# The fourth low part of an attention matrix moved from GpSimd to VectorE, in a four-layer graph network

## The chip, the cores and the metric

One core of a Trainium2 chip runs the kernel. The metric is the device time of one execution in microseconds (us). Three executions of the kernel before give a median of 1292.86 us (1292.32 to 1294.38).

## The reference

The input is 16 graphs of 512 nodes with 256 features, and one 512x512 matrix of edge weights for each graph. Four different graph layers follow one another; each adds its result to its input and normalizes the rows:

```python
x = _layernorm(x + _L0_gnn_ref(x, adj, W1, b1, W2, b2, W3, b3))   # three graph convolutions
x = _layernorm(x + _L1_gnn_ref(x, adj, W, a))                     # graph attention
x = _layernorm(x + _L2_gnn_ref(x, adj, W))                        # mean over neighbours, then a product
x = _layernorm(x + _L3_gnn_ref(x, adj, Wp, bp, C))                # tanh attention with 8 heads
```

The change lies in the second of them:

```python
Wh = jnp.einsum('bsi,io->bso', hidden_state, W)
e = Wh @ a[:OUT_F, :] + jnp.swapaxes(Wh @ a[OUT_F:, :], 1, 2)
attention = jnp.where(adjacent_matrix > 0.5, jax.nn.leaky_relu(e, negative_slope=0.2), NEG_INF)
attention = jax.nn.softmax(attention, axis=1)
h_prime = jnp.einsum('bst,bto->bso', attention, Wh)
return jax.nn.elu(h_prime)
```

## The kernel before, in words

**Numbers in two parts.** TensorE gets each fp32 operand as a high part (rounded by the write, names with H) and a low part (the number less its high part, names with L). A product is three matmuls: high by high, high by low, low by high (`product`, L791). So for nearly every operand ScalarE writes the high part with a copy, and another engine then writes the low part with one subtraction: VectorE by the helper `low` (L596) for operands that come out of PSUM, GpSimd for two that lie in SBUF.

**Tiles.** P = 128 rows; a graph is T = 4 blocks of 128 rows. A 512x512 matrix is four tiles of 128x512.

**The order of the work** is written out by hand. For each engine `ORDER` lists the steps of one turn of the loop; `walk` goes through this list once for each turn, and a step `3.pL0` in turn b works on graph b + 3 (nothing is done where there is no such graph). So four or five graphs are in flight, and each engine does its steps strictly in the listed order, waiting on semaphores for what the others make.

**The steps around the change**, for one graph:

- `e0` to `e3` on ScalarE (L486): the exponential of the masked scores, in tile `E`, with the sums of the rows in `ssum`.
- `p0` to `p3` on ScalarE (L491): the high part `pH` of the four tiles of `E`. In the list of ScalarE `p3` stands apart from the other three: `... 3.e3 2.vT0 2.vT1 3.wv0 3.p3 3.wv1 4.r0.0 2.Xp0 ...`
- `pL0` to `pL3` on GpSimd (L377): the low part, `pL = E - pH`. It is written over `E`. Behind them in GpSimd's list comes `3.whole0`, which overwrites the memory of `pH` (tile `mask` lies there) and so waits for TensorE's `at1` of the graph before.
- `rs` on VectorE (L657): the reciprocal of `ssum`.
- `wv0`, `wv1`: the values x1 times the reciprocal, high part on ScalarE (`wvH`, L499), low part on VectorE (`wvL`, L663), four instructions of 128x256.
- `at0`, `at1` on TensorE: the product of `wv` and `p`, 12 matmuls of 128x512 each. They wait for `wvL` and for all four tiles of `pL`.

In between each engine also works on the graph before, one layer further on: `vT0`, `vT1` turn the normalized rows `x3` on TensorE (L808), ScalarE copies the high part `zH` (L468), VectorE makes the low part `zL` (L596), and `Xp0`, `Xp1` on TensorE multiply them by `wp` (12 matmuls, the first one is `PS<-zH,wpH`). TensorE's list has here `... 4.bc 5.a0.0 5.a0.1 3.vT0 3.vT1 5.w0.0 5.w0.1 3.Xp0 3.Xp1`, and then from its start `3.at0 2.Xc0 ...` (its numbers are one higher at the end of a turn, since its turn begins elsewhere). `w0.0` and `w0.1` (`PS<-xTH,wH`, 12 matmuls) belong to a later graph and need nothing of these.

`n3.0`, `n3.1` and `n4.0`, `n4.1` are the normalizations behind the third and the fourth layer: statistics on VectorE (`stats`, `mv`), the rest on GpSimd (`veps`, `nmean`, `rstd`, `x`, L337 to L345). `T1` (L955) is TensorE's last step of the fourth layer.

Of the kernel before, what the change touches and what calls it, by code (L numbers as in the profile page):

```python
# [7 lines left out]
ALU = mybir.AluOpType  # L8
# [12 lines left out]
        3.LX 0.out 4.LA  # L21
    """,
    "gpsimd": """
        2.mask3 1.n3.0 1.n3.1 2.pL0 2.pL1 2.pL2 2.pL3 3.whole0 3.xb 3.whole1 3.whole2 3.mask0 3.mask1 2.n2.0
        2.n2.1 2.af0 3.whole3 2.af1 3.mask2 3.n1.0 2.af2 3.n1.1 2.af3 1.n4.0 1.n4.1 4.xs0 4.xs1
    """,
    "scalar": """
# [7 lines left out]
        1.Xc0 2.rdeg 3.s1.0 1.S0.0 1.S0.1 3.s1.1 2.y1 1.S1.0 1.S1.1 3.h1.0 2.er0 2.at0 1.S2.0 1.S2.1 2.n2.0  # L35
        3.h1.1 2.er1 1.Xc1 1.S3.0 2.at1 1.S3.1 2.n2.1 3.s2.0 3.s2.1 1.S4.0 1.S4.1 3.a2.0 1.S5.0 1.S5.1 1.T0
        2.zT0 1.S6.0 1.S6.1 3.n1.0 2.zT1 3.a2.1 1.S7.0 1.S7.1 3.n1.1 3.d0 2.G0 2.G1 1.T1 1.n4.0 3.d1 1.n4.1 2.u0
        2.ag0 2.n3.0 4.aT0 4.aT1 4.aT2 4.aT3 2.u1 3.m0 3.m1 2.ag1 3.m2 2.n3.1 4.g0.0 3.m3 4.g0.1 3.rs 2.vT0
        2.vT1 3.wv0 3.wv1 2.Xl0 4.h0.0 4.h0.1 2.Xl1 3.y0
    """,  # L40
    "tensor": """
# [86 lines left out]
def build(nc, x, adj, W1, b1, W2, b2, W3, b3, gatW, gata, sageW, Wp, bp, C, out):  # L128
# [7 lines left out]
    with ExitStack() as ctx:  # L136
        def sb(name, shape, dt=fp32):
            return ctx.enter_context(nc.sbuf_tensor(name, shape, dt))

        def sem(name):  # L140
            return ctx.enter_context(nc.semaphore(name))

        def signal(name, per, by=1):
            return Signal(sem(name), per, by)
# [17 lines left out]
        pH, pL = sb("pH", [P, T, N], f32r), sb("pL", [P, T, N], f32r)  # L162
        mask = nc.alloc_sbuf_tensor_at("mask", [P, T, N], fp32, offset=p_at)
        E = nc.alloc_sbuf_tensor_at("E", [P, T, N], fp32, offset=p_at + T * N * 4)
# [66 lines left out]
        act_z, act_e, act_p = signal("act_z", 4), signal("act_e", 4), signal("act_p", 4)  # L231
# [11 lines left out]
        dve_mv = {i: signal(f"dve_mv{i}", 2) for i in "1234"}  # L243
        dve_d = signal("dve_d", 2)
        dve_m, dve_rs, dve_wv = (signal(f"dve_{n}", m) for n, m in (("m", 4), ("rs", 1), ("wv", 2)))
        dve_er, dve_at = signal("dve_er", 2), signal("dve_at", 2)
        dve_rd0, dve_rdeg = signal("dve_rd0", 1), signal("dve_rdeg", 1)
        dve_G, dve_u, dve_ag = signal("dve_G", 2), signal("dve_u", 2), signal("dve_ag", 2)
# [1 line left out]

        pool_xs = signal("pool_xs", 2)
        pool_xb, pool_whole, pool_mask = (signal(f"pool_{n}", m) for n, m in (("xb", 1), ("whole", 4), ("mask", 4)))
        pool_pL, pool_af = signal("pool_pL", 4), signal("pool_af", 4)
        pool_veps = {i: signal(f"pool_veps{i}", 2) for i in "1234"}
        pool_nmean = {i: signal(f"pool_nmean{i}", 2) for i in "1234"}
        pool_rstd = {i: signal(f"pool_rstd{i}", 2) for i in "1234"}
# [20 lines left out]
        def f32(ap):  # L277
            return ap.bitcast(fp32)
# [268 lines left out]
        def _(dve):  # L547
            done = [0]

            def split(hi, lo, whole):  # L550
# [4 lines left out]
                done[0] += 1  # L555

            def prepare(step):

                spare = bank("PV0")
# [47 lines left out]
            def step(name, b):  # L607
# [40 lines left out]
                elif name[0] == "m":  # L648
                    t = int(name[1])
# [2 lines left out]
                    dve.wait_ge(pool_mask.sem, pool_mask.at(b, t))  # L652
                    dve.tensor_tensor_reduce(out=e, in0=e, in1=mask[:, t, :], scale=-1.0, scalar=3.0e38, op0=ALU.add,
                                             op1=ALU.min, accum_out=nmax[:, t:t + 1]).then_inc(dve_m.sem, 1)
                elif name == "rs":
                    dve.wait_ge(act_e.sem, act_e.at(b, 3))
                    dve.reciprocal(rsum[:], ssum[:]).then_inc(dve_rs.sem, 1)  # L657
                elif name[:2] == "wv":
                    q = int(name[2])
                    dve.wait_ge(act_wv.sem, act_wv.at(b, q))  # L660
                    for j in range(2):
                        t = 2 * q + j
# [33 lines left out]
                elif name[0] == "u":  # L696
# [4 lines left out]
                    for j in range(2):  # L701
                        t = 2 * q + j
# [43 lines left out]
                if b == 0:  # L746
                    prepare(name)

            walk("vector", step, B)

        @block.tensor
        def _(pe):
            def prepare(step):

                spare = bank("PV0")
# [42 lines left out]
            def free(unit, b):  # L798

                for readers in BANK[unit][1:]:  # L800
                    who, i, back = next((r for r in readers if 0 <= b - r[2] < B), (None, 0, 0))
                    if who is not None:
                        pe.wait_ge(last_read[who].sem, last_read[who].at(b - back, i))
# [25 lines left out]
            def step(name, b):  # L829
# [40 lines left out]
                elif name[:2] == "at":  # L870
                    h = int(name[2])
                    pe.wait_ge(dve_wv.sem, dve_wv.at(b, 1))
                    pe.wait_ge(pool_pL.sem, pool_pL.at(b, 3))
                    free(name, b)
                    product(bank(name), [((tile(wvH, t, h), tile(wvL, t, h)), (pH[:, t, :], pL[:, t, :])) for t in tt])\
                        .then_inc(pe_at.sem, 1)
# [82 lines left out]

            pe.wait_ge(zeroed, 4)  # L960
            walk("tensor", step, B)


# [20 lines left out]
```

## Time and profile before

| what | value |
|---|---|
| median of three executions | 1292.86 us |
| the profiled execution's own time | 1292.68 us |
| its span | 1290.9 us |
| mean granted TensorE clock | 0.974 of full speed |
| TensorE matmul busy | 1178.8 us, 91% |
| VectorE busy | 973.0 us, 75% |
| ScalarE busy | 830.2 us, 64% |
| GpSimd busy | 747.1 us, 58% |
| DMA | 37.05 MB, 29 GB/s |

PE is TensorE's matmul row, DVE VectorE, ACT ScalarE, POOL GpSimd. The span begins with the first recorded instruction. Matmuls are pipelined, so a row for one overlaps the next by a little; the busy time of PE is therefore no measure of how near it is to its peak, but a stretch without idle time in front of any of its instructions is one in which nothing held it up.

### The profile page before, as it was taken

The page shows a single profiled execution, that of the slowest core. Times are in us where ns is not written, and L with a number is a line of the kernel's source. Part 1 is how long each engine was busy: PE and PEld are TensorE (multiplying, and loading weights), DVE is VectorE, ACT ScalarE, POOL GpSimd, SP SyncE. Part 2 cuts the span into 40 slices and gives each one's busy share as a digit, 9 for nine tenths or more (in the row PEclk, how much of TensorE's full clock was granted, in tenths as well). Part 3 has the DMA queues.
Part 4 walks back from the last instruction along what each step waited for, and adds up shares of the span by engine and source line. Part 5 has one row for each costly group of instructions (what it writes and reads, how often), then busy time and mean ns, then how long its engine had stood idle before and what let it go on. Part 6 is the DMA issues. An engine that isn't in the chain of part 4 may idle for free.

```text
span 1290.9 us, 23221 instructions
## 1 busy us (share of the span) xinstructions
PE 1178.8 (91%) x8502; PEld 912.4 (71%) x8502; DVE 973.0 (75%) x1924; ACT 830.2 (64%) x1409; POOL 747.1 (58%) x952
## 2 busy tenths in 40 slices
PE   6688999999999999999999999999999999996854
PEld 5578778777777777777776867777786777774531
DVE  3457787887878788787878778787878878785845
ACT  2264767676676767677577767767676766765634
POOL 5147565684756567575656658475556747564321
PEclk8889999999999999999999999999999999997978
DMA  4101010020201001020101101020100202000000
GB/s 111 49 1 50 1 37 31 1 66 1 67 1 50 18 25 42 1 67 1 50 18 34 34 1 66 1 67 1 43 25 1 66 1 67 1 1 17 2 17 17
DMA packets 30768, 37.05 MB, mean 29 GB/s; under 512 B 4672, under 2 KB 22208, under 8 KB 30656
## 3 DMA queue, kind: packets, MB, share of 16 engines
q1 hardware_dynamic: 30656, 35.56, 8.7%
q8 instruction: 69, 1.13, 0.4%
q14 instruction: 43, 0.35, 0.1%
HBM read 27.17 MB, written 8.39 MB: 28 GB/s over the span
## 4 chain that ended last, share of the span: by engine, by line
PE 70%; POOL 18%; DVE 5%; issue 4%; ACT 1%; DMA 1%; POOLq 0%; SPq 0%; DVEq 0%; ACTq 0%
PE PS L791 47%; PE PS L947 9%; PE PS L934 9%; POOL x L345 6%; POOL rstd L340 4%; PE PS L808 3%; POOL sL L355 3%; POOL mask L372 2%; DVE attn L735 2%; POOL veps L337 1%; POOL nmean L338 1%; PE PS L955 1%; DVE stats L600 1%; PE PS L921 1%; DVE x L741 1%
## 5 line engine op out<-in xcount | busy, mean ns | idle before, releaser
L735 DVE TENSOR_TENSOR attn<-PS,adjF 128x1024 f32<-128x1024 f32 x256 | 302.1, 1217 | 34.6 <-PE PS L934 34.3
L536 ACT ACTIVATE attn<-attn 128x1024 f32<-128x1024 f32 x256 | 263.6, 1054 | 95.2 <-DVE attn L735 93.7
L367 POOL TENSOR_TENSOR mask<-adjH,adjL 128x512 f32<-128x512 f32 x64 | 82.7, 1305 | 188.3 <-PE PS L791 188.2
L337 POOL TENSOR_SCALAR veps<-mv 128x2 f32<-128x2 f32 x128 | 32.3, 252 | 230.2 <-DVE mv L604 222.0
L345 POOL TENSOR_SCALAR x<-x,nmean,rstd 128x256 f32<-128x256 f32 x256 | 142.4, 564 | 23.8 <-POOL rstd L340 23.8
L947 PE MATMUL PS<-attn,A 128*32 128x512 f32 x1024 | 134.1, 607 | 4.3 <-ACT attn L536 3.9
L596 DVE TENSOR_TENSOR xTL<-PS,xTH 128x512 fp32r<-128x512 f32 x96 | 65.7, 685 | 89.9 <-ACT xTH L452 62.5
L372 POOL TENSOR_SCALAR mask<-mask 128x512 f32<-128x512 f32 x64 | 124.2, 1941 | 5.6
L791 PE MATMUL PS<-adjH,sH 128*128 128x512 f32 x256 | 105.7, 413 | 15.6 <-DVE adjL L596 14.1
L384 POOL TENSOR_TENSOR adjF<-adjH,adjL 128x512 f32<-128x512 f32 x64 | 83.0, 1297 | 52.9 <-DVE attn L735 52.8
L791 PE MATMUL PS<-adjH,sL 128*128 128x512 f32 x256 | 101.2, 395 | 0.0
L791 PE MATMUL PS<-adjL,sH 128*128 128x512 f32 x256 | 101.0, 394 | 0.0
L600 DVE BATCH_NORM_STATS2 stats<-x 128x6 f32<-128x256 f32 x256 | 95.5, 415 | 1.3
L340 POOL TENSOR_TENSOR rstd<-veps,mhalf 128x2 f32<-128x2 f32 x128 | 96.0, 750 | 0.0
L934 PEld LDWEIGHTS PS<-XcH,XpH 32*128 32x128 f32 x512 | 24.7, 181 | 95.7 <-issue 59.5
L377 POOL TENSOR_TENSOR pL<-E,pH 128x512 fp32r<-128x512 f32 x64 | 84.2, 1349 | 4.9 <-ACT pH L491 4.9
L447 ACT ACTIVATE PS<-PS,bias 128x512 f32<-128x512 f32 x64 | 42.5, 664 | 65.7 <-PE PS L791 65.7
L791 PE MATMUL PS<-wH,xTH 128*128 128x256 f32 x256 | 76.7, 299 | 6.8 <-DVE xTL L596 6.8
L934 PE MATMUL PS<-XcH,XpH 32*128 32x512 f32 x512 | 64.8, 495 | 14.7 <-DVE attn L735 12.9
L791 PE MATMUL PS<-sH,adjH 128*128 128x256 f32 x256 | 75.4, 295 | 3.0 <-DVE sL L596 3.0
L791 PE MATMUL PS<-sgH,zH 128*128 128x256 f32 x256 | 76.7, 299 | 0.4 <-DVE zL L596 0.4
L791 PEld LDWEIGHTS PS<-adjH,sH 128*128 128x128 f32 x256 | 48.8, 191 | 38.4 <-POOL sL L355 17.7
(147 smaller groups left out, 3722.5 us busy)
## 6 DMA issues: line engine op xcount, KB each, us to landing
adjN<-in_adj SPq DMA_DIRECT2D x16, 1024.0 KB, 5.5
x<-in_x SPq DMA_DIRECT2D x16, 512.0 KB, 3.9
out<-x SPq DMA_DIRECT2D x16, 512.0 KB, 2.9
raw<-in_L_gnn_W SPq DMA_DIRECT2D x4, 256.0 KB, 6.8
raw<-in_L_gnn_W SPq DMA_DIRECT2D x1, 512.0 KB, 4.8
raw<-in_L_gnn_Wp SPq DMA_DIRECT2D x2, 128.0 KB, 5.2
bias<-in_L_gnn_b SPq DMA_DIRECT2D x1, 128.0 KB, 4.5
raw<-in_L_gnn_C SPq DMA_DIRECT2D x8, 4.0 KB, 1.6
```

Source lines behind the costliest of these rows:

```text
L340: pool.tensor_tensor(rstd[i][:, half], veps[i][:, half], mhalf[:, half], ALU.pow)\
L345: last = pool.tensor_scalar(dst[:, t, :], src[:, t, :], nmean[i][:, t:t + 1], rstd[i][:, t:t + 1], ALU.add, ALU.mult)
L367: pool.tensor_tensor(mask[:, m, :], f32(adjH[p][:, m, :]), f32(adjL[p][:, m, :]), ALU.add)\
L372: pool.tensor_scalar(mask[:, m, :], mask[:, m, :], 0.5, NEG_INF, ALU.is_le, ALU.mult)\
L377: pool.tensor_tensor(pL[:, t, :], E[:, t, :], f32(pH[:, t, :]), ALU.subtract)\
L384: pool.tensor_tensor(adjF[:, m, :], f32(adjH[p][:, m, :]), f32(adjL[p][:, m, :]), ALU.add)\
L536: act.activation(a[:], a[:], ACT.Tanh).then_inc(act_S.sem, 1)
L600: last = dve.bn_stats(stats[i][:, t, :], rows[:, t, :])
L735: dve.tensor_tensor(attn[(2 * i + j) % 4][:], PS[:, first:first + 2, :], adjF[:, m:m + 1, :].broadcast_to([P, 2, N]), ALU.mult).then_inc(d ...
L791: last = pe.matmul(dst, a, c, start=(i == 0), stop=(i == n - 1))
L934: last = pe.matmul(PS[:, first + r, :], a[rows, g, m * P:(m + 1) * P], c[rows, g, :], start=(c is XcH and a is XpH), stop=(a is XpL))
L947: last = pe.matmul(bank(f"PV{g}")[r * DH:(r + 1) * DH, :], XpN[:, m, f0:f0 + DH], attn[(2 * i + r // 2) % 4][:, r % 2, :], start=(m == 0), ...
```

## The change

In both lists of steps one entry moves: GpSimd no longer does `2.pL3` (it keeps `pL0` to `pL2`), and VectorE does `3.pL3` between `3.rs` and `2.vT0` (the leading numbers differ because the lists begin at other places; it is the same graph for `rs` and `pL3`, and the one before for `vT0`). The subtraction is the same, a tile of 128x512 with both inputs and the output in SBUF. `at0` and `at1` now wait for the third low part of GpSimd and for that of VectorE.

```diff
     "gpsimd": """
-        2.mask3 1.n3.0 1.n3.1 2.pL0 2.pL1 2.pL2 2.pL3 3.whole0 3.xb 3.whole1 3.whole2 3.mask0 3.mask1 2.n2.0
+        2.mask3 1.n3.0 1.n3.1 2.pL0 2.pL1 2.pL2 3.whole0 3.xb 3.whole1 3.whole2 3.mask0 3.mask1 2.n2.0
...
-        2.ag0 2.n3.0 4.aT0 4.aT1 4.aT2 4.aT3 2.u1 3.m0 3.m1 2.ag1 3.m2 2.n3.1 4.g0.0 3.m3 4.g0.1 3.rs 2.vT0
+        2.ag0 2.n3.0 4.aT0 4.aT1 4.aT2 4.aT3 2.u1 3.m0 3.m1 2.ag1 3.m2 2.n3.1 4.g0.0 3.m3 4.g0.1 3.rs 3.pL3 2.vT0
...
+        dve_pL = signal("dve_pL", 1)
...
-        pool_pL, pool_af = signal("pool_pL", 4), signal("pool_af", 4)
+        pool_pL, pool_af = signal("pool_pL", 3), signal("pool_af", 4)
...
+                elif name[:2] == "pL":
+                    t = int(name[2])
+                    dve.wait_ge(act_p.sem, act_p.at(b, t))
+                    dve.tensor_tensor(pL[:, t, :], E[:, t, :], f32(pH[:, t, :]), ALU.subtract).then_inc(dve_pL.sem, 1)
...
-                    pe.wait_ge(pool_pL.sem, pool_pL.at(b, 3))
+                    pe.wait_ge(pool_pL.sem, pool_pL.at(b, 2))
+                    pe.wait_ge(dve_pL.sem, dve_pL.at(b, 0))
```

VectorE's instructions around the reciprocal, in a turn in the middle of the program, before (each row is one instruction or a run of like ones: line, operation, output<-inputs, size, and the semaphores that it waits for, named after the engine and the step that raise them):

```order
L596 TENSOR_TENSOR xTL<-PS,xTH 128x512 [waits act_g0]
L657 RECIPROCAL rsum<-ssum 128x4 [waits act_e]
L596 TENSOR_TENSOR zL<-PS,zH 128x512 [waits act_vT] x2
L663 SCALAR_TENSOR_TENSOR wvL<-x,rsum,wvH 128x256 [waits act_wv]
L663 SCALAR_TENSOR_TENSOR wvL<-x,rsum,wvH 128x256
```

And with the change, at the same place (the line numbers are higher by the added lines):

```order
L597 TENSOR_TENSOR xTL<-PS,xTH 128x512 [waits act_g0]
L662 RECIPROCAL rsum<-ssum 128x4 [waits act_e]
L659 TENSOR_TENSOR pL<-E,pH 128x512 [waits act_p]
L597 TENSOR_TENSOR zL<-PS,zH 128x512 [waits act_vT] x2
L668 SCALAR_TENSOR_TENSOR wvL<-x,rsum,wvH 128x256 [waits act_wv]
L668 SCALAR_TENSOR_TENSOR wvL<-x,rsum,wvH 128x256
```

The subtraction, with its wait for ScalarE's `p3`, now stands ahead of both `zL` and of all of `wvL`.

ScalarE's order is not changed; this is where it makes what that instruction waits for:

```order
L486 ACTIVATE E,ssum<-E,nmax 128x512 [waits dve_m]
L468 ACTIVATE zH<-PS 128x512 [waits pe_vT] x2
L499 ACTIVATE wvH<-x,rsum 128x256 [waits pe_at,dve_rs]
L499 ACTIVATE wvH<-x,rsum 128x256
L491 ACTIVATE pH<-E 128x512 [waits act_e]
L499 ACTIVATE wvH<-x,rsum 128x256 [waits pe_at,dve_rs]
```

The fourth `pH` stands behind both copies `zH` and the first two `wvH`.

## Rows read from the trace of the kernel before

**Rows 1.** The page, part 4: the chain that ended last, shares by engine

```profile
PE 70%; POOL 18%; DVE 5%; issue 4%; ACT 1%; DMA 1%; POOLq 0%; SPq 0%; DVEq 0%; ACTq 0%
```

**Rows 2.** The chain in order of time, one turn: start us, us, engine and line

```profile
637.03 0.45 PE PS L955 x4
...
653.45 1.11 POOL x L345 x2
...
654.60 1.09 PE PS L808 x8
...
711.16 0.45 PE PS L955 x4
```

**Rows 3.** Busy us (x instructions) of PE, PEld, DVE, ACT, POOL; then PEclk, DMA, GB/s

```profile
662.00:714.00 52.00, 51.99 (x414) 38.62 (x413) 41.45 (x77) 34.13 (x53) 27.93 (x34) 1.00 0.10 31
```

**Rows 4.** VectorE in order of time: start us, us, instruction, [idle before <- ended by]

```profile
655.08 0.18 DVE L657 RECIPROCAL rsum<-ssum 128x4 f32<-128x4 f32 x1
655.92 1.29 DVE L596 TENSOR_TENSOR zL<-PS,zH 128x512 fp32r<-128x512 f32 x2 [0.66 <-ACT zH L468]
657.21 3.60 DVE L663 SCALAR_TENSOR_TENSOR wvL<-x,rsum,wvH 128x256 fp32r<-128x256 f32 x4
```

**Rows 5.** TensorE at the same place: the last of w0, the first of Xp, at0

```profile
658.05 0.39 PE L791 MATMUL PS<-xTH,wL 128*128 128x512 f32 x1
658.28 0.39 PE L791 MATMUL PS<-zH,wpH 128*128 128x512 f32 x1
...
661.00 0.40 PE L791 MATMUL PS<-pH,wvH 128*128 128x512 f32 x1
```

**Rows 6.** ScalarE at the same place

```profile
656.26 0.91 ACT L499 ACTIVATE wvH<-x,rsum 128x256 fp32r<-128x256 f32 x2
657.06 0.63 ACT L491 ACTIVATE pH<-E 128x512 fp32r<-128x512 f32 x1
```

**Rows 7.** GpSimd at the same place

```profile
654.51 5.22 POOL L377 TENSOR_TENSOR pL<-E,pH 128x512 fp32r<-128x512 f32 x4
672.32 1.29 POOL L367 TENSOR_TENSOR mask<-adjH,adjL 128x512 f32<-128x512 f32 x1 [12.59 <-PE PS L791]
```

**Rows 8.** The third low part and the first wvL, each alone

```profile
657.00 1.30 POOL L377 TENSOR_TENSOR pL<-E,pH 128x512 fp32r<-128x512 f32 x1
657.21 1.38 DVE L663 SCALAR_TENSOR_TENSOR wvL<-x,rsum,wvH 128x256 fp32r<-128x256 f32 x1
```

**Rows 9.** A VectorE subtraction of the same form, early: GpSimd idle, then working

```profile
12.76 0.69 DVE L554 TENSOR_TENSOR wL<-raw,wH 128x512 fp32r<-128x512 f32 x1
...
21.31 1.48 POOL L367 TENSOR_TENSOR mask<-adjH,adjL 128x512 f32<-128x512 f32 x1
...
21.67 1.66 DVE L554 TENSOR_TENSOR wL<-raw,wH 128x512 fp32r<-128x512 f32 x1
```

**Rows 10.** The last turn that has a pL3: ScalarE, VectorE, TensorE

```profile
1176.25 0.61 ACT L491 ACTIVATE pH<-E 128x512 fp32r<-128x512 f32 x1
...
1175.59 0.69 DVE L596 TENSOR_TENSOR zL<-PS,zH 128x512 fp32r<-128x512 f32 x1 [0.16 <-ACT zH L468]
...
1176.42 0.77 PE L791 MATMUL PS<-zH,wpH 128*128 128x512 f32 x1 [1.50 <-DVE zL L596]
```

**Rows 11.** TensorE's two other waits in the turn, ahead of a0.0 and of vT0

```profile
647.70 0.47 PE L791 MATMUL PS<-adjH,sH 128*128 128x512 f32 x1 [0.86 <-DVE adjL L596]
...
654.60 0.33 PE L808 MATMUL PS<-ident,x 128*128 128x128 f32 x1 [1.19 <-POOL x L345]
```

**Rows 12.** Two idle times of TensorE early in the program

```profile
77.01 0.50 PE L791 MATMUL PS<-xTH,wH 128*128 128x512 f32 x1 [1.92 <-DVE xTL L596]
...
104.88 0.36 PE L791 MATMUL PS<-sH,adjH 128*128 128x256 f32 x1 [1.50 <-DVE sL L596]
```

**Rows 13.** The granted clock behind the first of them (PEclk is the third value from the right)

```profile
77.00:78.00 1.00, 0.99 (x4) 0.81 (x5) 0.97 (x3) 0.92 (x3) 0.49 (x1) 0.87 0.00 0
78.00:81.00 3.00, 3.00 (x9) 2.32 (x8) 2.95 (x5) 1.30 (x3) 1.29 (x1) 0.50 0.00 0
```

## The prediction

> **What bounds the kernel now.** I read the chain that ended last first: 70% of it is TensorE, 18% GpSimd [rows 1]. That leaves two ways in which moving work from GpSimd to VectorE could matter, so the second view is the chain in order of time. Of 16 turns, those in the middle are alike to a few hundredths of a microsecond. One turn goes from `T1` at 637.03 to `T1` at 711.16, 74.13 us [rows 2]. It has two pieces. From `T1` the chain goes over VectorE's statistics to GpSimd (the normalization `n4`, `xs`, one mask, the normalization `n3`) and comes back to TensorE with the turning of `x3` at 654.60: 17.6 us, which ends with GpSimd's `x` (653.45 and 1.11 us). From there to the next `T1` it is TensorE alone. The third view, busy time by stretch, shows how tight that piece is: between 662 and 714 us TensorE is busy 51.99 of 52.00 us [rows 3]. Nothing in it can take up a delay, and a later `T1` starts the next GpSimd piece later by as much. So a delay of TensorE between `vT` and `T1` is paid in full, once in each turn.
>
> The fourth view is each engine in order of time where the change acts, 654 to 662 us. TensorE goes from the last matmul of `w0` (658.05) to the first of `Xp0` (658.28) and on to `at0` (661.00) in steps of 0.23 us, with no wait [rows 5]. VectorE has made the reciprocal at 655.08 to 655.26, both `zL` at 655.92 to 657.21 and `wvL` by 660.81 [rows 4]. ScalarE writes the fourth `pH` only at 657.06 to 657.69, behind `zH` and two `wvH` [rows 6]. GpSimd does the four `pL` from 654.51 to 659.73 and is then idle for 12.59 us, until TensorE's `at1` lets it overwrite the mask [rows 7].
>
> **What is removed.** GpSimd loses one subtraction, the end of its 5.22 us [rows 7]. Its next instruction waits for TensorE anyway, at the end of those 12.59 us, and `at0` does not wait for it today: 659.73 lies 1.27 us ahead of 661.00 [rows 5, 7]. So this gains nothing; the idle time grows. `wvL` also gets shorter. Its four instructions take 3.60 us [rows 4]; the first alone takes 1.38 us, from 657.21, and ends 0.29 us behind the GpSimd instruction that ran from 657.00 to 658.30 [rows 8]. It is plainly held up by it. But `wvL` ends at 660.81, and the matmul that needs it starts in step at 661.00: no gain for TensorE either.
>
> **What is added: a wait with a queue behind it.** VectorE's new instruction stands behind the reciprocal (done at 655.26) and waits for the fourth `pH`, which is there at 657.69 [rows 4, 6]. VectorE so stands still for 2.4 us, and queued behind it are both `zL`, whose inputs were ready at 655.92, and then `wvL`. TensorE's `Xp0` waits for the second `zL`.
>
> How long does the subtraction take? The trace has the same form on VectorE twice, 128x512 with two inputs from SBUF: 0.69 us with GpSimd idle, and 1.66 us where a GpSimd instruction ran (21.31 to 22.79); that one ended at 23.33, 0.54 us behind GpSimd's end [rows 9]. The third `pL` runs on GpSimd until 658.30 [rows 8], across the moment when VectorE wants to start. By the nearest row then VectorE's instruction ends at 658.30 + 0.54 = 658.84; by the free price it would end at 657.69 + 0.69 = 658.38. I take the first: it is the same overlap of the same two engines. The two `zL` take 1.29 us and start 0.08 us before the end of what is ahead of them (two of 0.69 make 1.29), so they end at 658.84 - 0.08 + 1.29 = 660.05. From the end of a `zL` to the first matmul of `Xp0` that waits for it go 0.14 us (1175.59 + 0.69 = 1176.28, then 1176.42) [rows 10]. `Xp0` starts at 660.19 and not at 658.28: **1.91 us later**. With the free price: 659.59 + 0.14 = 659.73, 1.45 us later.
>
> The Trainium skill ("SBUF — State Buffer", section "Who interferes with whom") says that a VectorE instruction with two SBUF inputs and a GpSimd instruction that reads SBUF take turns at a shared read port, whoever comes first keeping it to its end. The 1.38 us and the 1.66 us agree with that. By this rule the sum is that of 1.91 us for each turn; without it, that of 1.45.
>
> Behind that nothing more is late. GpSimd is idle by then, so `wvL` is not held up; an instruction with half the elements of a `zL` takes no longer than its 0.69 us, so the four are done within 4 x 0.69 = 2.76 us of 659.97, by 662.73, while `at0` comes up 661.00 - 658.28 = 2.72 us behind `Xp0`, at 662.91. `at0`'s second new wait, for the subtraction itself, is long over. ScalarE's and VectorE's further steps (`Xp`, `Xl`, `Xc`) follow TensorE and shift with it.
>
> **How often.** 16 graphs have a `pL3`. For graphs 1 to 14 it stands in a turn with `vT` of the graph before, in a full pipeline: 14 x 1.91 = 26.7 us. For graph 0 no `zL` stands behind it; it is at most one instruction of 0.69 us, and I count nothing. For graph 15 the trace differs: the fourth `pH` ends at 1176.86 and `Xp0` already starts at 1176.42 [rows 10]. With the change it ends at 1176.86 + 0.69 - 0.08 + 1.29 + 0.14 = 1178.90, 2.5 us later. TensorE runs at half clock there (0.77 us for a matmul that takes 0.39 elsewhere [rows 5, 10]), and the longer idle time may hold it there for a little more of `Xp`: I add 0.5 us. That makes 3.0 us.
>
> **Sum.** 26.7 + 3.0 = 29.7 us on the profiled execution's 1292.68: **1322.4 us**, 2.3% slower. Its own time lies 0.2 us below the median of 1292.86, which changes nothing. With the free price: 14 x 1.45 + 2.5 = 22.8, 1315.5 us. A measurement of this kernel can tell about 0.2%, 2.6 us, from no change.
>
> **Rivals.**
>
> *The clock falls as well.* TensorE will stand idle from 658.44, the end of its last `w0` matmul, to 660.19: 1.75 us in every turn. Early in the program an idle time of 1.92 us (before 77.01) was followed by the lower level, 1.2 GHz, from within 77 to 78 until 81 us, while one of 1.50 us (before 104.88) was not [rows 12, 13]. 1.75 lies between. A fall costs 3.0 us at 0.50 and some 0.26 us of the microsecond before at 0.50 (0.87 on average), so about 1.7 us of full speed [rows 13]. In half of the turns it makes 7 x 1.7 = 12, 1334 us; in all 14 of them 24, 1346 us. Against it: with the free price the idle time is only 1.29 us, and the only fall in these rows came behind a longer one. Chance 0.17.
>
> *The wait is hidden.* TensorE waits twice more in a turn, 0.86 us for `adjL` and 1.19 us for GpSimd's `x` [rows 11]. Were these waits for work that does not hang on TensorE's own `T1`, later arrival would use them up: 2.05 us against 1.91, and the time would stay at 1292.7, or 1295 with the last turn. Against it: in the chain the second is the end of the piece that starts with `T1` [rows 2], so it moves with the delay. The first could shrink only in favour of the second. Chance 0.06.
>
> *The relief of GpSimd reaches the path, and it is faster.* The 18% of the chain on GpSimd [rows 1] would shrink if the fourth `pL` stood between `T1` and `vT`, or if GpSimd's next wait were short. It would be worth its 5.22 - (658.30 - 654.51) = 1.43 us each, 16 x 1.43 = 23 us, 1270 us. It decides from the point at which the idle time behind the `pL` is under 1.43 us; the trace has 12.59 [rows 7], and the chain's GpSimd piece ends at 654.56, before the first `pL` is done [rows 2, 7]. Chance 0.03.
>
> The forecast itself, with either price of the subtraction, keeps 0.74.
>
> **How the numbers follow.** Forecast 1322.4 us. The range begins at 1313, a little under the free price (1315.5), for a turn or two in which the delay is not paid, and ends at 1336, which takes in the clock falling in about half of the turns. It leaves out the other half of that rival and the two on the other side, some 0.18. Slower by over 0.2%: 0.74 + 0.17 + a trace of the second rival (absorbed in part), 0.92. Within 0.2%: 0.05. Faster: 0.03.
>
> **What would show each step.** VectorE: idle for 2.4 us ahead of `pL<-E,pH`, ended by ScalarE's `pH`; that instruction near 1.1 us long, against 0.69 if it is not held up. TensorE: an idle time of about 1.75 us in front of the first `PS<-zH,wpH`, ended by VectorE's `zL`, where there is none now; a turn of 76.0 us instead of 74.13. `wvL`: four in under 2 us instead of 3.60. The waits of 0.86 and 1.19 us as before. GpSimd: idle longer ahead of the mask. The forecast is wrong if `Xp0` follows `w0` without a wait, if the turn grows by less than its delay, or if matmuls of 0.63 us and a PEclk below 1.00 turn up in the middle turns.

## The result, and the profile after

The changed kernel takes 1325.15 us in the median of four runs (1321.15 to 1325.41), the kernel before beside it 1293.57 (1292.32 to 1294.38). The ratio is 1.0236, with a 95% interval of 1.0217 to 1.0255. The profiled execution took 1325.41 us, its span is 1323.6.

Part 1 of the page, busy time of each engine, its share of the span, instructions:

```profile
PE 1185.3 (90%) x8502; PEld 912.4 (69%) x8502; DVE 959.1 (72%) x1940; ACT 831.0 (63%) x1409; POOL 724.2 (55%) x936
```

VectorE is given 16 instructions and is busy for 14 us less in all, 959.1 against 973.0: an instruction that waits for the port counts as busy, and `wvL` no longer does. Neither busy time says anything of the 32 us. The chain that ended last, by engine, does:

```profile
PE 65%; POOL 17%; DVE 7%; issue 4%; ACT 4%; DMA 1%; POOLq 0%; SPq 0%; DVEq 0%; ACTq 0%
```

VectorE and ScalarE take a larger share of it than before, TensorE a smaller one [rows 1]. The chain in order of time shows where, once in each turn:

```profile
649.88 0.45 PE PS L961 x4
...
666.30 1.11 POOL x L346 x2
...
670.03 0.53 ACT pH L492
670.59 1.12 DVE pL L659
671.71 1.21 DVE zL L597 x2
...
726.01 0.45 PE PS L961 x4
```

Between GpSimd's `x`, which lets `vT` start as before, and the rest of the turn now stand ScalarE's fourth `pH`, the new subtraction and the two `zL`. From `T1` to `T1` it is 76.13 us, against 74.13 [rows 2]. VectorE at that place, in order of time:

```profile
667.95 0.18 DVE L662 RECIPROCAL rsum<-ssum 128x4 f32<-128x4 f32 x1
670.59 1.12 DVE L659 TENSOR_TENSOR pL<-E,pH 128x512 fp32r<-128x512 f32 x1 [2.46 <-ACT pH L492]
671.63 1.27 DVE L597 TENSOR_TENSOR zL<-PS,zH 128x512 fp32r<-128x512 f32 x2
672.83 1.66 DVE L668 SCALAR_TENSOR_TENSOR wvL<-x,rsum,wvH 128x256 fp32r<-128x256 f32 x4
```

Three things answer to [rows 4]: an idle time of 2.46 us that ScalarE's `pH` ends, `zL` 2.8 us later behind the reciprocal than before (3.68 against 0.84), and `wvL` in 1.66 us instead of 3.60. GpSimd's third `pL` and its next instruction:

```profile
669.85 1.31 POOL L378 TENSOR_TENSOR pL<-E,pH 128x512 fp32r<-128x512 f32 x1
```

```profile
687.16 1.29 POOL L368 TENSOR_TENSOR mask<-adjH,adjL 128x512 f32<-128x512 f32 x1 [16.00 <-PE PS L796]
```

The first ends at 671.16, VectorE's subtraction 0.55 us behind that, at 671.71: it was held up. The second has waited 16.00 us instead of 12.59 [rows 7]. The 3.41 us more are the 1.43 us of the subtraction that it no longer does and the 1.97 us by which the turn is longer; all of the relief went into that wait. TensorE's three waits of the turn:

```profile
660.55 0.47 PE L796 MATMUL PS<-adjH,sH 128*128 128x512 f32 x1 [0.87 <-DVE adjL L597]
667.46 1.09 PE L813 MATMUL PS<-ident,x 128*128 128x128 f32 x8 [1.19 <-POOL x L346]
```

```profile
673.05 0.47 PE L796 MATMUL PS<-zH,wpH 128*128 128x512 f32 x1 [1.74 <-DVE zL L597]
```

The first two are as they were [rows 11]. The third is new: before, `Xp0` followed `w0` in step [rows 5]. Behind it nothing is taken up; the busy time of TensorE in the 52 us that follow `at0`:

```profile
676.00:728.00 52.00, 51.99 (x411) 38.46 (x410) 41.00 (x71) 35.02 (x54) 27.50 (x32) 1.00 0.07 24
```

It is 51.99 of 52.00 us again, at full clock. In the last turn that has a `pL3`:

```profile
1199.55 1.97 PE L813 MATMUL PS<-ident,x 128*128 128x128 f32 x8 [8.68 <-POOL x L346]
1205.54 0.77 PE L796 MATMUL PS<-zH,wpH 128*128 128x512 f32 x1 [4.02 <-DVE zL L597]
```

TensorE stands idle for 4.02 us there, against 1.50 [rows 10].

### The profile page after: what moved, and what is told of

It is laid out like the page before. It is cut to its first block, busy times and chain, and to the rows that moved or that the text cites. A ratio compares the mean times of both kernels' runs of the same rounds, so it can differ in the third digit from the quotient of the medians.

```text
span 1323.6 us, 23253 instructions
## 1 busy us (share of the span) xinstructions
PE 1185.3 (90%) x8502; PEld 912.4 (69%) x8502; DVE 959.1 (72%) x1940; ACT 831.0 (63%) x1409; POOL 724.2 (55%) x936
## 3 DMA queue, kind: packets, MB, share of 16 engines
q8 instruction: 69, 1.13, 0.4%
## 4 chain that ended last, share of the span: by engine, by line
PE 65%; POOL 17%; DVE 7%; issue 4%; ACT 4%; DMA 1%; POOLq 0%; SPq 0%; DVEq 0%; ACTq 0%
PE PS L796 43%; PE PS L953 9%; PE PS L940 9%; POOL x L346 5%; POOL rstd L341 4%; POOL sL L356 2%; POOL mask L373 2%; PE PS L813 2%; DVE zL L597 1%; POOL veps L338 1%; POOL nmean L339 1%; DVE pL L659 1%; DVE attn L740 1%; PE PS L961 1%; DVE stats L601 1%
## 5 line engine op out<-in xcount | busy, mean ns | idle before, releaser
L796 PE MATMUL PS<-gH,adjH 128*128 128x256 f32 x256 | 73.8, 288 | 0.0
```

The source lines that it names most:

```text
L796: last = pe.matmul(dst, a, c, start=(i == 0), stop=(i == n - 1))
```

## The experiments

Each ran beside the kernel before on the same chip. A turn is measured from VectorE's second reciprocal to its fifteenth, over 13; the last part from the sixteenth to the end of the span. TensorE's idle time is that before `Xp0` in the middle turns. The diffs are cut to the steps or expressions that change; the counts of the semaphores that change with them are left out. Those of e1, e3, e4, e6, e9 and e11 are against the changed kernel, those of e5, e8, e10 and e12 against the kernel before.

| kernel | median us | ratio to before, 95% | turn us | idle us | last part us |
|---|---|---|---|---|---|
| before (profile) | 1292.86 | | (1100.11 - 135.90) / 13 = 74.17 | none | 119.7 |
| the change | 1325.15 | 1.0217 to 1.0255 | (1124.74 - 134.86) / 13 = 76.14 | 1.75 | 125.8 |
| e1, behind zL | 1293.42 | 0.9989 to 1.0017 | 74.16 | none | 123.1 |
| e5, the wait alone | 1311.66 | 1.0121 to 1.0160 | 75.13 | 0.71 | 125.5 |
| e4, port free | 1316.90 | 1.0167 to 1.0210 | 75.74 | 1.31 | 123.6 |
| e3, pH early | 1305.15 | 1.0073 to 1.0106 | 74.91 | 0.50 | 121.8 |
| e8, left out | 1295.20 | 0.9992 to 1.0024 | 74.12 | none | 123.3 |
| e6, last graph only | 1297.82 | 1.0015 to 1.0048 | 74.11 | none | 126.5 |
| e9, chain and pL3 | 1319.62 | 1.0168 to 1.0238 | 76.13 | none | 121.7 |
| e10, chain only | 1322.05 | 1.0174 to 1.0258 | 75.99 | none | 121.7 |
| e11, mask and pL3 | 1299.22 | 1.0035 to 1.0076 | 74.34 | none | 123.2 |
| e12, mask only | 1298.04 | 1.0027 to 1.0055 | 74.33 | none | 123.4 |

### e1: the same subtraction, behind zL

```diff
-3.rs 3.pL3 2.vT0 2.vT1 3.wv0 3.wv1
+3.rs 2.vT0 2.vT1 3.pL3 3.wv0 3.wv1
```

> The same subtraction on VectorE, but behind both zL instead of ahead of them. Theory (the cost is the queue behind the wait): zL and Xp0 go back to their old places, the subtraction waits until GpSimd's third pL ends (about 658.30 on the scale of the kernel before) and wvL still ends by about 660.5, ahead of at0. Time 1293 to 1294 us, turn 74.15 us, no idle time before Xp0. Rival (the subtraction costs VectorE a place on the path wherever it stands, or its wait for the port does): 1305 to 1325 us, with TensorE waiting for wvL or for the subtraction before at0.

The ratio is 1.0003. VectorE and, in a second fence, TensorE's first `Xp0` and `at0` matmuls:

```profile
656.05 1.29 DVE L597 TENSOR_TENSOR zL<-PS,zH 128x512 fp32r<-128x512 f32 x2 [0.67 <-ACT zH L469]
657.86 1.13 DVE L659 TENSOR_TENSOR pL<-E,pH 128x512 fp32r<-128x512 f32 x1 [0.52 <-ACT pH L492]
658.91 1.66 DVE L668 SCALAR_TENSOR_TENSOR wvL<-x,rsum,wvH 128x256 fp32r<-128x256 f32 x4
```

```profile
658.41 0.39 PE L796 MATMUL PS<-zH,wpH 128*128 128x512 f32 x1
...
661.13 0.39 PE L796 MATMUL PS<-pH,wvH 128*128 128x512 f32 x1
```

VectorE waits for the same `pH` and is held up at the same port (1.13 us); only nothing that TensorE needs soon stands behind it. The whole loss of the middle turns is the place in the queue. The rival falls.

### e5: the wait alone

```diff
+                elif name == "kp":
+                    dve.wait_ge(act_p.sem, act_p.at(b, 3))
...
-3.rs 2.vT0
+3.rs 3.kp 2.vT0
```

This is the kernel before, with all four subtractions on GpSimd, and a bare wait in VectorE's list.

> The kernel before, with all four pL on GpSimd, and on VectorE only the wait for the fourth pH between the reciprocal and zL. Theory: zL starts at 657.7 on the scale of before instead of 655.92, Xp0 is 0.9 us late (idle time before it 0.7 us), wvL is held up by GpSimd as before but ends before at0. 14 x 0.9 = 12.6 and about 2 to 4 for the last turn: 1308 to 1311 us. So the wait alone is a bit under half of the loss, the instruction and the port the rest. Rival (a wait alone costs nothing, since TensorE could have had it hidden; all of the loss is the subtraction's own time on VectorE): 1293 to 1296 us.

```profile
664.44 1.29 DVE L596 TENSOR_TENSOR zL<-PS,zH 128x512 fp32r<-128x512 f32 x2 [2.47 <-ACT pH L491]
```

The idle time of 2.47 us is the changed kernel's; TensorE's is 0.71 us, a turn 0.96 us longer than before. So a wait that issues no work costs half of what the change costs. The total of 1311.66 lies a little above the 1308 to 1311 us that were expected.

### e4: the port free

```diff
-        2.mask3 1.n3.0 1.n3.1 2.pL0 2.pL1 2.pL2 3.whole0
+        2.mask3 1.n3.0 1.n3.1 2.pL0 2.pL1 3.whole0
...
-3.rs 3.pL3 2.vT0 2.vT1 3.wv0 3.wv1 2.Xl0
+3.rs 3.pL3 2.vT0 2.vT1 3.wv0 3.wv1 3.pL2 2.Xl0
```

> The changed kernel with the third pL also taken from GpSimd and done by VectorE behind wvL, so that GpSimd is idle when VectorE's fourth one starts. Theory (of the delay of a turn about 0.45 us is the shared port): the fourth pL takes 0.69 us instead of 1.12, the idle time before Xp0 is 1.30 us instead of 1.75, a turn 75.7 us; 14 x 0.45 and the last turn unchanged: 1318.5 us against 1325. Rival (the 1.12 us are the instruction's own time here): 1325 us, unchanged. The third pL on VectorE, 0.69 us behind wvL, ends before at0 either way.

```profile
665.73 0.69 DVE L659 TENSOR_TENSOR pL<-E,pH 128x512 fp32r<-128x512 f32 x1 [2.48 <-ACT pH L492]
```

With GpSimd idle from 665.05 on, the same instruction takes 0.69 us instead of 1.12, and a turn is 0.40 us shorter than with the change, against 0.45 expected; the total is 1316.90 us, against 1318.5. The 1.12 us are thus not the instruction's own.

### e3: the high part early

```diff
-3.e3 2.vT0 2.vT1 3.wv0 3.p3 3.wv1
+3.e3 3.p3 2.vT0 2.vT1 3.wv0 3.wv1
```

> The changed kernel with ScalarE's fourth pH moved ahead of zH. VectorE then has its input about 2 us earlier, while the subtraction keeps its place ahead of both zL. Theory (the cost is the late pH): pH is there at about 655.7 on the scale of before, the subtraction ends by about 656.4, and zL, now held by zH about 0.5 us later, ends near 657.6, which Xp0 at 658.28 does not feel. 1293 to 1296 us. Rival (an instruction ahead of zL is itself too much, or the port holds it through two GpSimd subtractions in a row): 1303 to 1325 us, with an idle time of TensorE before Xp0 that is still there.

The theory's 1293 to 1296 us missed; 1305.15 us and the idle time that is still there are what the rival had named, and so is the reason, two GpSimd subtractions in a row. VectorE, then GpSimd's first, second and third `pL`:

```profile
660.50 0.18 DVE L662 RECIPROCAL rsum<-ssum 128x4 f32<-128x4 f32 x1
661.16 1.87 DVE L659 TENSOR_TENSOR pL<-E,pH 128x512 fp32r<-128x512 f32 x1 [0.48 <-ACT pH L492]
```

```profile
659.93 1.28 POOL L378 TENSOR_TENSOR pL<-E,pH 128x512 fp32r<-128x512 f32 x1
```

```profile
661.18 1.30 POOL L378 TENSOR_TENSOR pL<-E,pH 128x512 fp32r<-128x512 f32 x1
```

```profile
662.43 1.75 POOL L378 TENSOR_TENSOR pL<-E,pH 128x512 fp32r<-128x512 f32 x1
```

VectorE's wait went from 2.46 to 0.48 us as intended. But its subtraction starts at 661.16, when GpSimd's first one still runs for 0.05 us, and GpSimd's second one starts 0.02 us behind it. That second one is served first: VectorE ends at 663.02 (661.16 and 1.87, rounded), 0.54 us behind its end at 662.48. The earlier start bought a longer hold: 1.87 us instead of 1.12. TensorE still waits 0.50 us. My theory had left the hold out.

### e8: GpSimd's relief alone

```diff
-2.pL0 2.pL1 2.pL2 2.pL3 3.whole0
+2.pL0 2.pL1 2.pL2 3.whole0
...
-(pH[:, t, :], pL[:, t, :])) for t in tt])\
+(pH[:, t, :], pL[:, min(t, 2), :])) for t in tt])\
```

The low part of the fourth tile is left out of the computation; the product takes the third tile's in its place, so that TensorE's work is the same.

> The kernel before with GpSimd's fourth low part left out (the product takes the third tile's low part in its place), nothing added on VectorE. Theory: GpSimd's fourth subtraction is off the path and its removal is worth nothing: 1293 us, although wvL gets shorter (first held up, the rest free: about 2.6 us instead of 3.6) and GpSimd idles longer ahead of the mask. Rival (relief of GpSimd reaches the path): 1270 to 1285 us.

```profile
658.07 2.56 DVE L663 SCALAR_TENSOR_TENSOR wvL<-x,rsum,wvH 128x256 fp32r<-128x256 f32 x4
```

The ratio is 1.0008. `wvL` gains a microsecond (2.56 against 3.60 [rows 4]) and GpSimd waits 14.01 us ahead of the mask; the turn is 74.12 us. Removing the fourth subtraction from GpSimd is worth nothing measurable.

### e6: only the last graph

In this kernel VectorE's `pL3` stands ahead of both `zL` for graph 15 and behind them for the other 15:

```diff
+                    if (name[3:] == "a") != (b == B - 1):
+                        return
...
-3.rs 3.pL3 2.vT0 2.vT1 3.wv0
+3.rs 3.pL3a 2.vT0 2.vT1 3.pL3 3.wv0
```

> The subtraction on VectorE stands ahead of zL only for the last graph, for the other 15 behind both zL (which cost nothing). This measures the term of the last turn by itself. Theory: the term that I put at 3.0 us was too small, since TensorE's longer idle time of 4.0 us there lengthens the lower clock beyond Xp: 5 to 6 us, 1298 to 1299 us on a median of 1293. Rival: the last turn costs the 2.5 to 3.0 us that I wrote, 1296 us, and the 3 us by which the sum was short lie in the 14 middle turns.

The ratio is 1.0031, which is 4.0 us on 1294.17, with an interval of 1.9 to 6.2. It is above the 3.0 of the sum and below the theory's 5 to 6, and excludes neither. TensorE's idle time before `Xp0` in the last turn that has a `pL3` is 4.01 us, as in the changed kernel (4.02).

### e9 and e10: an attempt at the path

GpSimd's relief could only count between `T1` and `vT`. So its fourth mask went out of that piece, and on VectorE the statistics that GpSimd waits for went ahead; with the subtraction on VectorE behind `zL` (e9), and with all four on GpSimd (e10).

```diff
-        2.mask3 1.n3.0 1.n3.1
+        1.n3.0 1.n3.1
...
-2.af3 1.n4.0
+2.af3 3.mask3 1.n4.0
...
-2.u1 3.m0 3.m1 2.ag1 3.m2 2.n3.1 4.g0.0
+2.u1 2.ag1 2.n3.1 3.m0 3.m1 3.m2 4.g0.0
```

> A version meant to beat both. The fourth mask moves on GpSimd from behind xs, in the piece between T1 and vT, to the idle time ahead of n4; on VectorE u1, ag1 and the statistics n3.1 go ahead of the three masked minima m0 to m2. The fourth low part is made by VectorE behind both zL. Theory: TensorE's wait for the normalized x (1.19 us a turn) goes, that for adjL (0.86) stays: 1.0 to 1.2 us in each of about 14 turns, 1276 to 1280 us. Rival (something else between T1 and vT is as late: the statistics of n3.1, ScalarE's copies, or wvL before at0): 1288 to 1294 us.

> The same two moves, but the fourth low part stays with GpSimd as in the kernel before. Theory: with vT about 1.2 us earlier, wvL, which GpSimd's third and fourth pL hold up (3.60 us against 1.66), comes late for at0 by up to 1 us, so this gains less than the version with the subtraction on VectorE: 1280 to 1290 us, and TensorE waits ahead of at0. Rival (wvL still comes in time): the same time as with it, within 2 us.

Both are 2% slower than before: 1.0203 and 1.0216, outside of every range that was expected. The chain of e9 in order of time, in a middle turn:

```profile
661.04 0.77 DVE stats L601 x2
...
663.99 0.62 ACT pH L492
...
667.54 0.49 ACT xTH L434
668.05 0.70 DVE xTL L597
```

The statistics are now ahead of the masked minima, which holds up ScalarE's exponentials and, behind them in its queue, the copy `xTH` that `w0` needs: a new path over ScalarE, the same trap as in the change. TensorE waits for it in front of `w0`, where it did not wait before. The same place in this turn and in one two turns later:

```profile
668.80 0.50 PE L796 MATMUL PS<-xTH,wH 128*128 128x512 f32 x1 [0.93 <-DVE xTL L597]
```

```profile
820.04 0.63 PE L796 MATMUL PS<-xTH,wH 128*128 128x512 f32 x1 [0.94 <-DVE xTL L597]
```

```profile
820.30:823.70 3.40, 3.40 (x9) 2.61 (x9) 2.71 (x6) 2.74 (x7) 1.80 (x2) 0.50 0.00 0
```

The second of them is followed by a granted clock of 0.50 for 3.4 us, the first is not. Four of the 13 turns measured in e9 and three in e10 have such a fall; they take 77.2 us, the others 75.6. So a turn without a fall is 1.5 us longer than before, and each fall adds 1.6 us, close to the 1.7 us at which the prediction had priced one.

Where the expectation for e10 was a gain smaller than that of e9, both lose, so that comparison says nothing.

### e11 and e12: the same with the minima in place

```diff
-2.ag1 3.m2 2.n3.1 4.g0.0
+2.ag1 2.n3.1 3.m2 4.g0.0
```

The mask is moved as above, `m0` and `m1` stay where they were.

> The fourth mask moved on GpSimd to the idle time ahead of n4, the fourth low part on VectorE behind both zL, and on VectorE only the statistics n3.1 go ahead of the minimum m2; m0 and m1 stay where they were, so that ScalarE's exponentials and the copy for w0 are in time. Theory: what made the version with u1, ag1 and n3.1 ahead of all minima slow was the late m0 and m1, which held ScalarE and the operands of w0; with them in place GpSimd's normalization ends 0.7 to 1.0 us earlier in the turn (its second half then starts when the statistics are there, about 0.6 us earlier, its first when the store of the output is done): 14 x 0.7 to 1.0, 1280 to 1285 us on a median of 1293.5. Rival (the masked minima and the normalization now hold each other up at the shared port, or m2 is late for ScalarE): 1292 to 1300 us.

> The same two moves with all four low parts on GpSimd, as in the kernel before. Theory: the low part on VectorE behind zL has 0.7 us to spare before at0 (wvL ended at 660.57 against 661.13) and wvL in the kernel before has 0.2 us; if vT comes 0.7 to 1.0 us earlier, both are a little late and this one by 0.2 to 0.5 us more a turn: 3 to 7 us slower than the version with the subtraction on VectorE. Rival (ScalarE's fourth pH moves with vT and keeps both in step): the two within 2 us.

1299.22 and 1298.04 us, ratios 1.0056 and 1.0041. Restoring `m0` and `m1` won back 20 us of e9, but no gain is left. GpSimd in e11, the normalization `n3.0`:

```profile
649.89 0.78 POOL L338 TENSOR_SCALAR veps<-mv 128x2 f32<-128x2 f32 x1 [0.54 <-DMA out<-x]
650.75 0.52 POOL L339 TENSOR_SCALAR nmean<-mv 128x2 f32<-128x2 f32 x1
651.24 0.70 POOL L341 TENSOR_TENSOR rstd<-veps,mhalf 128x2 f32<-128x2 f32 x1
652.12 1.60 POOL L346 TENSOR_SCALAR x<-x,nmean,rstd 128x256 f32<-128x256 f32 x2 [0.18 <-POOL rstd L341]
```

`n3.0` starts about 1 us earlier, measured from the reciprocal (6.8 us ahead of it instead of 5.7), must now wait 0.54 us for the store of the graph before (it overwrites `x3`), and runs on top of VectorE's minima, whose two inputs lie in SBUF. `veps` takes 0.78 us where it takes 0.23 elsewhere in the same trace, and the two `x` 1.60 instead of 1.10. The range and the mechanism are the rival's: that the two hold each other up is read from the durations side by side, and no run takes the minima away to show it by itself. The subtraction's place makes no difference here (e11 and e12 are within 1.2 us, as the rival of e12 had it); since TensorE waits for `x` as long as before (1.23 and 1.25 us, before 1.19), the premise of e12's theory was not met either.

None of these versions beats the kernel before.

## Why the prediction was right, point by point

**The turn.** Forecast were an idle time of 2.4 us on VectorE, a subtraction of 1.1 us, `Xp0` 1.91 us late with TensorE idle for 1.75 us; the trace has 2.46, 1.12, 1.90 (`Xp0` 5.10 us behind the reciprocal instead of 3.20) and 1.74. The turn grew by 76.14 - 74.17 = 1.97 us, not 1.91. The rest is a cost of restarting that I left out: the first matmul behind the idle time takes 0.47 us against 0.39, and the next follows it after 0.31 us (673.05, 673.36) instead of 0.23. Over 14 turns that is 14 x 1.97 = 27.6 us against 26.7.

**The parts of it**, one experiment each, per turn: the wait alone 0.96 (e5), the instruction itself 75.74 - 75.13 = 0.61 (e4 less e5), the shared port 76.14 - 75.74 = 0.40 (the change less e4). They stand in a queue ahead of `zL`, and there they cost 1.97; behind `zL` they cost nothing (e1). The Trainium skill's rule ("SBUF — State Buffer", "Who interferes with whom") that a VectorE instruction with two SBUF inputs and a GpSimd instruction that reads SBUF exclude one another is what these runs show: 1.12 us beside GpSimd, 0.69 without it, 1.87 where a whole GpSimd instruction went first. Which of two goes first is less simple than in the prediction: in e3 VectorE's recorded start lies 0.02 us ahead of that of the GpSimd instruction that was served before it.

**What was costed at nothing.** GpSimd's lost subtraction was worth nothing (e8), since the wait that follows grew instead. The faster `wvL` (1.66 us) was worth nothing, and was in time for `at0`.

**The last turn.** `Xp0` came 1205.54 - 1197.78 = 7.76 us behind the sixteenth reciprocal, before 1176.42 - 1171.18 = 5.24: 2.52 us later, where 2.5 were forecast. With the lower clock `at0` came 2.85 us later (1210.48 against 1181.03, from the same reciprocals), where the sum had 3.0. By itself it measured 4.0 us (1.9 to 6.2, e6).

**The sum.** 1322.4 us were forecast, 1325.15 measured. Of the 2.75 us 0.9 are the restarts, and 0.9 is that the sum started from the 1292.68 us of the profiled execution, while the kernel before was now at 1293.57. What is left, about 1 us, is as much as the last turn measured in e6 above its 3.0 us: 27.6 and 4.0 are 31.6 us, and 1325.15 - 1293.57 is 31.58. That these agree so closely is in part luck, as the interval of e6 is 4 us wide and the kernel before alone ran between 1289.77 and 1297.37 us over the comparisons. The profiles make the step look larger in the last part, 119.7 us to 125.8; but e1 and e8, which lose nothing, have 123.1 and 123.3 there. So 3.4 us of those 6.1 are no effect of the change: the profiled execution before had a short last part. The granted clock goes with it. The last part in the kernel before and in e1 (the mean clock is the third value from the right):

```profile
1171.18:1290.87 119.69, 76.54 (x556) 47.39 (x556) 68.01 (x103) 55.68 (x73) 29.71 (x51) 0.84 0.03 10
```

```profile
1171.20:1294.33 123.13, 80.53 (x556) 49.27 (x556) 68.20 (x104) 55.71 (x73) 28.23 (x50) 0.80 0.03 9
```

It is 0.84 there, and 0.80 in e1, e8, e6 and the change. The spread of the kernel before goes the same way: of its 19 executions beside e6 the three with a mean clock of 0.976 or 0.977 took 1290.0 to 1290.4 us, the others, at 0.971 to 0.974, took 1292.2 to 1297.4. What decides which of the two an execution gets is not settled.

**The rivals.** The clock did not fall in a middle turn: PEclk is 1.00 from 676 to 728 us, and every idle time before `Xp0` from graph 1 to 14 was 1.74 or 1.75 us without a following matmul at the lower level. The two other waits of TensorE did not shrink (0.87 and 1.19 us). GpSimd's relief did not reach the path.

## What to carry to other kernels

An instruction that moves to an engine brings its wait with it, and what stands behind it in that engine's queue pays: ask when its input is ready, against when those of the next ones are. Here half of the loss was the wait without any work, and two places further back in the list the same instruction with the same wait cost nothing. A busy share is no reason to relieve an engine; look at the wait behind the work that is taken away, and, before two engines are put side by side, at whether both read SBUF there.

## What the runs showed of the hardware that was not expected

An instruction that starts earlier can end later in relation to its start: the subtraction on VectorE took 1.87 us when it started 0.02 us ahead of GpSimd's second one, and 1.12 us when it came 0.74 us behind the start of one (670.59 against 669.85), in both cases ending 0.54 or 0.55 us behind GpSimd's end. It also works the other way, and for tiny instructions: GpSimd's `veps` of 128x2 took 0.78 us instead of 0.23 beside VectorE's masked minima. And an idle time of TensorE of 1.75 us in each of 14 turns left its clock at the upper level, where one of 1.92 us early in the kernel before was followed by the lower one [rows 12, 13]. The length of one idle time does not decide it alone: in e9 the clock fell in some of the middle turns behind waits of 1.34 to 1.37 and 0.93 us, and in others behind the same two waits it did not.
